# One nine-row product a group, a ring of 32 gathered tiles and two VectorE waits in the max pass of a four-layer graph network

## What was changed

The four nine-row products of 128 columns become one of 512 columns, issued first, which starts the accumulation of the whole bank; the others add to it. The ring for the max pass has 32 slots: the old 16 and 16 in a free part of plane 4, with semaphores of their own, and TensorE's loop body covers eight steps where it had four. VectorE waits for its own scan before it issues the compare, and for its own compare before it issues the one-hots. The change in `stages_of` only keeps the unrolled second lap of TensorE whole.

```diff
@@ -38,6 +38,7 @@
 TPAD = SJ * P
 QUADS = SLOTS // GROUP
 QPL = RING // GROUP
+DEEP = 2
 CREDIT = RING + GROUP
 LOOPS = SLOTS // RING
 CB = 7
@@ -242,6 +243,7 @@
         split_step, split_done, folded, agg_out = sem("split_step"), sem("split_done"), sem("folded"), sem("agg_out")
         sqrt_in, sqrt_out = sem("sqrt_in"), sem("sqrt_out")
         gathered = [sem(f"gathered{q}") for q in range(QPL)]
+        max_rows_in = [sem(f"max_rows_in{q}") for q in range(DEEP * QPL)]
         sel_ready = sem("sel_ready")
         mm_done = sem("mm_done")
         acc_done = sem("acc_done")
@@ -388,7 +390,8 @@
         runT = part(4, 0, 0, 1).rearrange("p (g n) -> p g n", g=GROUP)
         rowbc = part(4, 0, 1, QPL).bitcast(bf16).rearrange("p (q c n) -> p q c n", q=QPL, c=2)
         w9 = part(4, 0, 1 + QPL, QPL // 2).bitcast(bf16).rearrange("p (q n) -> p q n", q=QPL)
-        sig = scaled
+        far = pl[:, 4, (1 + QPL + QPL // 2) * 512:(1 + QPL + QPL // 2) * 512 + (DEEP - 1) * RING * D].rearrange("p (r w) -> p r w", w=D)
+        max_rows = [ring[:, s, 0:D] for s in range(RING)] + [far[:, s, :] for s in range((DEEP - 1) * RING)]
 
         def used(p, s):
 
@@ -418,7 +421,7 @@
 
             if isinstance(it, str):
                 return q < lag
-            return q >= lag if isinstance(it, int) else True
+            return q >= lag if isinstance(it, int) and it == 0 else True
 
         @block.sync
         def _(sp):
@@ -568,7 +571,14 @@
                     else:
                         await_out(pool, "mix", MIX * c + m)
                     pool.tensor_tensor(chunk(a, c), chunk(a, c), chunk(b, c), ALU.add).then_inc(pooled, 1)
-            gather(L2, tab2, D)
+            pool.wait_ge(tab_written, 16 * CHUNKS * (L2 + 1))
+            for t in range(QUADS):
+                q = t % (DEEP * QPL)
+                pool.wait_ge(mm_done, used(L2, t * GROUP + GROUP - 1 - DEEP * RING))
+                for g in range(GROUP):
+                    at = t * GROUP + g
+                    pool.indirect_dma_start(max_rows[q * GROUP + g], None, tab2[:, :],
+                                            bass.IndirectOffsetOnAxis(idxT[:, at:at + 1], 0)).then_inc(max_rows_in[q], 16)
 
             for c in range(CHUNKS):
                 pool.wait_ge(gated, c + 1)
@@ -1029,8 +1039,10 @@
                     dve.wait_ge(run_ready, T + (QPL - 2))
                     before = LOW if (isinstance(it, int) and q == 2) else run[:, (q - 3) % 2, GROUP * P - 1:GROUP * P]
                     dve.tensor_tensor_scan(run[:, (q - 2) % 2, :], rowbc[:, (q - 2) % QPL, 1, :], msg, before, ALU.add, ALU.max).then_inc(run_ready, 1)
+                    dve.wait_ge(run_ready, T + (QPL - 1))
                 if not isinstance(it, str):
                     transposed_one_hots(at, q + 1)
+                    dve.wait_ge(st_ready, T + 2)
                 if stages_of(it, q, 2):
 
                     one_hots(dlLT, q, at * RING + (q - 2) * GROUP).then_inc(sel_ready, 1)
@@ -1631,24 +1643,25 @@
             pe.wait_ge(hb_low, CHUNKS)
             pe.wait_ge(ld_blk, 16)
 
-            def max_step(it, q):
+            def max_step(it, q, deep=0, h=0):
                 at = LOOPS if isinstance(it, str) else it
                 T = at * QPL + q
                 if not isinstance(it, str):
 
                     first = blocks_at(mybir.EngineType.PE, at * RING + q * GROUP)
-                    pe.wait_ge(gathered[q], at * (16 * GROUP) + 16 * GROUP * (L2 * LOOPS + 1))
+                    pe.wait_ge(max_rows_in[h * QPL + q], deep * (16 * GROUP) + 16 * GROUP)
                     pe.wait_ge(st_ready, T + 1)
                     pe.wait_ge(hid_out, T + (QPL - 1))
+                    pe.matmul(ps[:, q % 2, :], c9[:, :], w9[0:9, q, :], start=True, stop=False, skip_group_check=True)
                     for g in range(GROUP):
                         s = q * GROUP + g
                         to = ps[:, q % 2, g * P:(g + 1) * P]
                         cut = slice(g * P, (g + 1) * P)
 
-                        pe.matmul(to, ring[:, s, 0:D], ident, start=True, stop=False)
+                        pe.matmul(to, max_rows[h * RING + s], ident, start=False, stop=False, skip_group_check=True)
                         for k in range(PARTS):
-                            pe.matmul(to, hb_parts[k][:, bass.ds(first[g], P)], selT[:, q % 2, cut], start=False, stop=False)
-                        last = pe.matmul(to, c9[:, :], w9[0:9, q, cut], start=False, stop=True)
+                            last = pe.matmul(to, hb_parts[k][:, bass.ds(first[g], P)], selT[:, q % 2, cut], start=False, stop=(k == PARTS - 1),
+                                             skip_group_check=True)
                     last.then_inc(mm_done, GROUP)
                 if stages_of(it, q, 1):
 
@@ -1671,11 +1684,13 @@
                         last = pe.transpose(ps[:, 4, g * P:(g + 1) * P], run[:, (q - 2) % 2, g * P:(g + 1) * P], ident)
                     last.then_inc(runT_done, 1)
 
-            for q in range(QPL):
-                max_step(0, q)
-            with pe.Fori(1, LOOPS) as i:
+            for h in range(DEEP):
                 for q in range(QPL):
-                    max_step(i, q)
+                    max_step(h, q, 0, h)
+            with pe.Fori(1, LOOPS // DEEP) as i:
+                for h in range(DEEP):
+                    for q in range(QPL):
+                        max_step(i * DEEP + h, q, i, h)
             for q in range(3):
                 max_step("end", q)
             pe.wait_ge(ld_wA, 32)
```

## The computation

```python
def _L2_gnn_ref(h, w, src, dst, W1, b1, W2, b2, U1, c1, U2, c2):
    msg_in = jnp.concatenate([h[src], h[dst], w[:, None]], axis=1)
    msg = jax.nn.relu(msg_in @ W1 + b1) @ W2 + b2
    agg = jax.ops.segment_max(msg, dst, num_segments=n)
    agg = jnp.where((deg > 0)[:, None], agg, jnp.zeros((), h.dtype))
    upd_in = jnp.concatenate([h, agg], axis=1)
    return jax.nn.relu(upd_in @ U1 + c1) @ U2 + c2
...
h = jnp.maximum(_layernorm(x, axis=-1), 0.0)
x = x + _L2_gnn_ref(h, edge_weight, src, dst, ...)
```

## The kernel as it stood

| | us |
|---|---|
| median of 3 runs | 5505.01 |
| the profiled execution's own time | 5508.14 |
| its span in the trace | 5506.0 |
| first and last product of the max pass (identity products) | 3535.5, 4610.8 |

### Profiler output for the unedited kernel

The page is one execution under the profiler, slowest core; times in us unless marked ns, Lnnn a source line. Parts: engine busy times, 40 slices in busy tenths (PEclk is TensorE's granted clock), DMA queues, the critical chain, the costliest instruction groups (busy, mean ns, idle before and its releaser), DMA issues.

```text
span 5506.0 us, 105682 instructions
## 1 busy us (share of the span) xinstructions
PE 4936.4 (90%) x28343; PEld 3553.0 (65%) x28344; DVE 3690.7 (67%) x9572; ACT 2746.2 (50%) x7063; POOL 1714.5 (31%) x1720
## 2 busy tenths in 40 slices
PE   3688887999999999889999998799999999888888
PEld 2344444888888888644444444577777777666665
DVE  4899997343344333488888888666666666787876
ACT  3477775111111111388888888433333334667664
POOL 1000000000000000077777776477777773000001
PEclk8899999999999999999999999799999999999999
DMA  3455555555555555222222222233333342323320
GB/s 94 111 162 160 164 159 185 191 185 180 180 190 185 201 193 191 81 60 55 56 55 56 55 56 48 79 104 102 104 104 102 104 102 49 136 105 118 120 113 24
DMA packets 396036, 650.01 MB, mean 118 GB/s; under 512 B 99831, under 2 KB 338386, under 8 KB 370639
## 3 DMA queue, kind: packets, MB, share of 16 engines
q1 hardware_dynamic: 330844, 526.22, 28.6%
q0 software_dynamic: 54832, 117.48, 9.1%
q10 hardware_dynamic: 10052, 2.53, 0.2%
HBM read 511.57 MB, written 134.42 MB: 117 GB/s over the span
## 4 chain that ended last, share of the span: by engine, by line
PE 59%; POOL 13%; DVE 9%; issue 9%; DMA 4%; ACT 3%; SPq 2%; ACTq 0%; DVEq 0%; POOLq 0%
PE ps L1538 22%; POOL rg L555 13%; PE ps L1729 7%; PE ps L1648 6%; PE ps L1657 4%; PE ps L1664 3%; DVE rg L840 3%; PE ps L1650 3%; PE ps L1651 2%; DMA A_d<-scaled 2%; PE ps L1522 2%; SPq L482 2%; PE ps L1436 2%; PE ps L1671 2%; ACT scaled L1214 1%
## 5 line engine op out<-in xcount | busy, mean ns | idle before, releaser
L555 POOL DMA_INDIRECT rg<-tab_L,idxT x1664 | 1626.1, 977 | 2771.6 <-DMA tab_L<-planes 2260.0
L1538 PE MATMUL ps<-planes 128*128 128x384 bf16 (+1 forms) x7350 | 1226.0, 327 | 20.1 <-DVE planes L853 16.7
L1538 PEld LDWEIGHTS ps<-planes 128*128 128x128 f16 (+1 forms) x7350 | 1036.8, 142 | 173.2 <-issue 23.6
L1271 ACT ACTIVATE scaled<-onehot,rg 128x128 f32<-128x128 f32 x2912 | 873.8, 387 | 176.2 <-DMA rg<-tab_L,idxT 168.1
L1594 PE MATMUL ps<-scaled,rg 128*128 128x512 f32 x1664 | 907.4, 636 | 0.0
L1214 ACT ACTIVATE scaled<-ps 128x392 f16 x1184 | 541.0, 500 | 277.6 <-DMA A_d<-scaled 128.5
L1593 PEld LDWEIGHTS ps<-rg,onehot 128*128 128x128 f32 x1664 | 283.7, 189 | 591.2 <-DVE planes L944 460.8
L840 DVE TENSOR_SCALAR rg<-onehot,planes 128x392 f16<-128x392 f16 x2368 | 577.8, 316 | 11.6 <-PE ps L1522 7.2
L1522 PE MATMUL ps<-rg 128*128 128x392 f16 x2368 | 560.7, 362 | 22.4 <-DVE rg L840 3.0
L1233 ACT ACTIVATE rg<-rg 128x128 bf16<-128x128 f32 (+1 forms) x150 | 46.4, 309 | 1067.8 <-DVE rg L887 1067.8
L944 DVE TENSOR_TENSOR planes<-planes,ps 128x512 f32 x832 | 571.3, 687 | 0.4 <-issue 0.4
(11 more groups left out here) (269 smaller groups left out, 7246.0 us busy)
## 6 DMA issues: line engine op xcount, KB each, us to landing
planes<-A_d SPq DMA_DIRECT2D x196, 1568.0 KB, 8.2
A_d<-scaled SPq DMA_DIRECT2D x1184, 98.0 KB, 1.7
planes<-rows_d SPq DMA_DIRECT2D x209, 256.0 KB
rg<-tab_L,idxT POOLq DMA_INDIRECT x1664
real_row<-real_d SPq DMA_DIRECT2D x200, 32.0 KB, 4.1
planes<-w_d SPq DMA_DIRECT2D x209, 9.0 KB
tab_L<-planes SPq DMA_DIRECT2D x7, 476.0 KB, 3.1
x_keep<-planes SPq DMA_DIRECT2D x7, 448.0 KB, 3.0
```

The costliest lines, as they stand in the source:

```text
L555: pool.indirect_dma_start(ring[:, q * GROUP + g, 0:width], None, table[:, :], bass.IndirectOffsetOnAxis(idxT[:, at:at + 1], 0)).then_inc(g ...
L1271: last = act.activation(scaled[:, s % 4, m * P:(m + 1) * P], onehot[:, q % 2, g, :], ACT.Copy, scale=ring[:, s, D + m:D + m + 1])
L1538: last = pe.matmul(ps_agg(u), a_blk[n % ABUF][:, 0:w, k], q_rows[l % 2][:, k].rearrange("p t n -> p (t n)"), start=(k == 0), stop=(k == BL ...
```

## A guess before measuring

TensorE was taken to bound the max pass before, GpSimd's gathers after, at about 5.04 us a group; with some 5 us regained at the start, 41 us off gave 5464 us, 5446 to 5484 in 8 of 10 cases.

## Measured

The edit cost 1.7% of the run time.

The change made the kernel slower: 5604.99 us (median) against 5508.35 for the kernel before, timed beside it. The ratio is 1.0171, 95% interval 1.016 to 1.0182; it leaves out executions far above the rest, such as one of the new kernel of 6399 us at a granted clock of 0.70. The forecast was 5464 us.

What follows compares the result with a forecast made beforehand.

Steps and rivals of the forecast that it cites:

- TensorE bounds the pass before, with no idle time: Max pass before the change: TensorE sets the pace at 5.13 us a group, without idle time; VectorE has slack.
- TensorE would gain 0.30 us a group: Max pass, nine-row products: removing three saves TensorE 0.30 us a group, 62 us in all, if nothing else binds.
- GpSimd would bind then: Max pass after the change: GpSimd's gathers, 4.97 us a group when free, set the pace over TensorE's 4.83 us.
- Some 0.05 to 0.1 us of stretching would be left a group: Max pass gathers: VectorE's waits leave 0.05 to 0.1 us of stretching, so a group's gathers need about 5.04 us.
- The deep ring would give 5 us at the start: Start of the max pass: the deeper ring regains some 5 us that GpSimd spent waiting for free slots.
- The sum: Whole max pass: gathers at about 5.04 us a group and some 5 us at the start take 41 us off.
- The strongest way to the other side: Max pass: VectorE collides with one gather per group by 0.4 us, 5.38 us a group, 5550 us; chance of slower 0.05.

## Review

### Why the prediction was wrong

The main cause in short: a gather that nothing disturbs takes GpSimd 0.94 us; what it takes beyond that is called stretch here. In the max pass GpSimd's gathers set the pace of the new kernel, and VectorE's scan and one-hots stretch them by 0.71 us a group of four where it was 0.16.

**TensorE bounds the pass before, with no idle time.** That reading held, but it was half of it. GpSimd's gathers ran at the same 5.16 us a group with nothing between them but 0.31 us of issue each, and never waited for a slot between 3600 and 4600 us. Both engines were full. A gather engine with no waits is no engine with slack, even where the consumer has no idle time.

**TensorE would gain 0.30 us a group.** The sum took 0.15 us for each of the three products removed and 0.15 back for the longer one. TensorE gains 0.69 at full clock: each small product costs 0.30, and by the difference the one that is left costs 0.52. In the timeline after, products by W2 of successive groups that did not wait start 4.47 us apart; before the change it was 5.16:

```profile
4097.50 1.08 PE L1670 MATMUL ps<-planes,matB 128*128 128x512 f32 x2
...
4099.83 0.38 PE L1655 MATMUL ps<-planes,c 9*128 9x512 bf16 x1
...
4101.97 1.08 PE L1670 MATMUL ps<-planes,matB 128*128 128x512 f32 x2
```

The term was too small by more than half, and the gain was worth nothing, since the gathers do not come faster.

**GpSimd would bind then.** This was right: after the change the chain of waits lies on the gathers (76% in them and 21% in the issue between them, 4000 to 4200 us), and with one gather of four left out the kernel took 5363 us, with TensorE busy throughout.

**Some 0.05 to 0.1 us of stretching would be left a group, as the waits keep VectorE's instructions apart, so that the gathers of a group need 5.04 us.** This is the step that failed. The stretch went up, from 0.16 to 0.71 us a group between 3700 and 4400 us, which makes 5.00 + 0.71 = 5.71 us a group, against 5.16. Over all 832 gathers of the pass it went from 0.22 to 0.69 us a group; 0.47 us in each of 208 groups is 97 us, and the pass took 96 us longer. This is the main cause of the loss. The runs show three parts of it:

- VectorE's scan (1.28 us, both inputs in SBUF) stretches a gather that begins 0.1 to 1.1 us behind the scan's start: it ends 2.04 us behind that start, 0.76 behind the scan's end, whether the compare begins at 1.2 (without the waits) or at 1.5 us (with them). The one stretched gather of 1.35 us in the timeline of before had been put down to the compare and the one-hots, which the two new waits move back; it began 0.7 us behind a scan's start, and no wait moves that scan. Beside the scan a group lost 0.12 us before and 0.50 after. With the scan cut to an eighth, and all else of the new kernel kept, stretching fell to 0.06 us a group and the kernel took 5475 us, 130 us less. The Trainium skill, page "SBUF — State Buffer", section "Who interferes with whom", says that a VectorE instruction with two SBUF inputs contends with a GpSimd instruction that reads SBUF; the gathers read their indices there. By that rule, the scan and the one-hots should stretch gathers and the additions, which have one input in PSUM, should not: the trace agrees, with up to 0.9 us beside the scan, 0.21 beside the one-hots, and at most 0.01 us for the 92 gathers that begin while an addition runs (3700 to 4600 us after the change).
- TensorE's shorter group. Gathers free of stretch need 5.00 us a group and TensorE needed 5.16, so some stretch was bearable; and in half of the groups before the change a gather began within 0.1 us of the scan's start, where it is not stretched at all. The trace of before repeats a pattern of four groups from 3600 to 4480 us: TensorE takes 20.64 us for them and sixteen free gathers take 19.98, so one gather in the cycle comes 0.5 to 0.7 us into a scan (now and then a second, 0.9 us into another) and is held until 2.04 us behind its start, and in the group behind it a gather begins 0.04 us behind the scan and goes free. With the single product alone in the old kernel, TensorE waited for gathers and the kernel took 5562 us against 5514 (ratio 1.0085): 0.44 us of stretch a group where it was 0.16, as a gather was stretched beside 99 of 129 scans where it was 36 of 136. That the old rhythm was held by TensorE's even pace is my reading of this; no run holds the phase fixed to prove it.
- VectorE's two new waits. I took them for a help, as they keep VectorE's instructions apart. They do the opposite: they move the one-hots from 1.5 to 2.0 us behind the scan's start, so that they still run when the gather after the stretched one begins, 2.3 us behind it. That costs 0.21 us in nearly every group (120 of 123 between 3700 and 4400 us), about 44 us in all. The trace of before shows it too: near the end of its pass VectorE waits for a load, the one-hots start 2.3 us behind the scan, and a gather that begins inside them takes 1.22 us. Taking the waits out of the new kernel brought it from a ratio of 1.0171 to 1.0077 of the kernel before, about 50 us (5557 us). Put alone into the old kernel they cost 63 us by the ratio of 1.0115 (5579 us), as they leave 5.21 us a group for the gathers where TensorE needs 5.16, and the gathers then meet the scan more as well.

By the ratios the single product alone costs 47 us and the waits alone 63, together 110, where the whole change costs 94 (0.0171 of 5508), and the deep ring accounts for only some 5 of the difference; so each spoils in part what the other has spoiled already.

**The deep ring would give 5 us at the start.** Before the change three gathers waited 1.7 to 2.3 us each for a slot, 6.0 us in all with the 0.3 us of issue in each; after it none did. With the single product the kernel took 4.5 us less with the deep ring than without it, and with the waits 5.5 less, at the edge of the spread of single runs (3 to 6 us either way); right in size, as far as these runs can tell.

**The sum.** 41 us was taken off, but the figures beside it do not add up to that: 5.04 us a group against 5.13 (39 groups in 200 us) or 5.17 (the whole pass over 208) is 19 or 27 us, and with the 5 us of the start 24 or 32. This did not turn the sign; the stretch did.

**The strongest way to the other side** was named as a collision in every group by 0.4 us, 5550 us. It was the right mechanism with a chance of 0.05. It put the new kernel 45 us above the old one, and it measured about twice that. The price came from the one stretched gather of 1.35 us; sorting all gathers of the trace of before by their distance from the scan's start gives the price of a collision, up to 0.9 us, and shows the narrow free place. With gathers 1.25 us apart and a window 1.0 us wide, gathers at random would meet it in four groups of five and lose 0.5 us there on average, about 0.4 us a group. That estimate, from the trace of before, would have said 5.4 us a group: slower.

The granted clock of 0.91 is an effect. TensorE pauses for gathers and part of its products then run at 1.2 GHz, but between 4000 and 4200 us GpSimd's gaps are issue gaps of 0.3 us throughout, so this held up no gather. With three gathers a group the clock is back at 1.00 and TensorE has no idle time (4000 to 4200 us).

### What to carry to other kernels

When an engine is taken off the critical path, look at what comes next with its real, contended cost. A gather issued by GpSimd can be held by a VectorE instruction that runs at the same time, as by the scan here: sort the gathers' lengths by the distance from the start of each VectorE instruction, and take the price from that table, above all when the loop's pace will change, since a steady loop can hide the price by where the gathers happen to fall. A wait on an engine with slack is not free either: it moves that engine's instructions under another engine's.

### What the runs showed of the hardware that I had not expected

- A gather's stretch depends on its start to a tenth of a microsecond: begun 0.0 to 0.1 us behind the scan's start it takes 0.94 us, begun 0.1 to 0.2 us behind it, 1.87, and from there on less the later it begins, as all of them end 2.04 us behind the scan's start.
- A product of nine rows and 128 columns between f32 and bf16 products cost 0.30 us here, not the 0.15 between its start and the next weight load. Without it, the time from tile to tile falls from 0.74 to 0.44 us: besides that 0.15, the time from the first of the three bf16 weight loads before it to the next weight load falls from 0.37 to 0.22 us.
